# Pooling edges of a graph layer: two heads per product, sums copied out by ScalarE, adds moved

**Profile.** The page is one execution under the profiler, slowest core; times in us unless marked ns, Lnnn a source line. Parts: engine busy times, 40 slices in busy tenths (PEclk is TensorE's granted clock), DMA queues, the critical chain, the costliest instruction groups (busy, mean ns, idle before and its releaser), DMA issues. The chain is left out here.

```text
span 4177.5 us, 103073 instructions
## 1 busy us (share of the span) xinstructions
PE 3102.2 (74%) x29864; PEld 2469.4 (59%) x29865; DVE 2727.1 (65%) x8908; ACT 1906.4 (46%) x8400; POOL 2454.0 (59%) x2373
## 2 busy tenths in 40 slices
PE   3777772798888878888888888888837555555597
PEld 2554551487777647777764777776635444444575
DVE  8888886488888647788864788886432455555423
ACT  0222220387777238777732777774204122222032
POOL 1777776477777246777733677773024677777001
PEclk9655555899999989999999999999958655555599
DMA  2111003466666135666622566663117633333000
GB/s 65 52 51 32 1 1 91 157 174 194 196 196 193 58 122 162 192 193 195 194 87 97 167 194 192 197 194 104 38 48 252 77 102 102 102 102 97 26 13 18
DMA packets 209061, 493.69 MB, mean 118 GB/s; under 512 B 73145, under 2 KB 97301, under 8 KB 207880
## 3 DMA queue, kind: packets, MB, share of 16 engines
q0 software_dynamic: 149120, 429.71, 36.8%
q1 hardware_dynamic: 59799, 62.33, 4.8%
HBM read 430.59 MB, written 62.94 MB: 118 GB/s over the span
## 5 line engine op out<-in xcount | busy, mean ns | idle before, releaser
L1145 POOL DMA_INDIRECT kv<-kv_table,slot_dst x1200 | 1261.4, 1051 | 410.0 <-issue 364.0
L1283 PE MATMUL sc_ps<-ae_q,ae_kT 128*128 128x128 f32 x4992 | 642.7, 283 | 14.8 <-ACT ae_kT L1154 13.7
L1283 PEld LDWEIGHTS sc_ps<-ae_q,ae_kT 128*128 128x128 f32 x4992 | 589.5, 194 | 52.2 <-ACT ae_q L1172 13.7
L1171 ACT ACTIVATE ae_q<-qT 64x32 f32 x2496 | 567.9, 228 | 113.4 <-issue 33.7
L1198 DVE TENSOR_TENSOR totals<-totals,out_ps 128x32 f32 x2496 | 445.8, 179 | 208.5 <-DVE totals L1198 1.9
L744 POOL DMA_INDIRECT edge_records<-rec_c,idx x416 | 419.9, 1009 | 220.6 <-issue 129.0
L1267 PE MATMUL kT_ps<-ident,kv 128*128 128x128 f32 x2496 | 344.3, 281 | 263.4 <-DMA kv<-kv_table,slot_dst 237.7
L1172 ACT ACTIVATE ae_q<-qT 64x32 f32 x2496 | 529.3, 212 | 0.0
L1897 POOL DMA_INDIRECT kv<-feature_table,slot_dst x412 | 412.8, 1002 | 131.5 <-issue 125.3
L1214 DVE TENSOR_REDUCE ae_own<-sc_ps 128x64 f32<-128x1024 f32 x312 | 381.6, 1223 | 134.2 <-PE sc_ps L1283 131.2
L1154 ACT ACTIVATE ae_kT<-kT_ps 128x512 f32<-128x512 f32 x624 | 338.9, 595 | 246.6 <-PE kT_ps L1267 244.5
(11 more groups left out here) (445 smaller groups left out, 5614.6 us busy)
## 6 DMA issues: line engine op xcount, KB each, us to landing
kv<-kv_table,slot_dst POOLq DMA_INDIRECT x1248
et_w<-in_EW SPq DMA_DIRECT2D x56, 192.5 KB
expert_in<-kv SPq DMA_DIRECT2D x14, 512.0 KB, 2.6
et_xs<-expert_in SPq DMA_DIRECT2D x56, 128.0 KB, 3.5
expert_out<-et_o POOLq DMA_DIRECT2D x56, 128.0 KB, 3.6
edge_records<-rec_c,idx POOLq DMA_INDIRECT x416
kv<-feature_table,slot_dst POOLq DMA_INDIRECT x416
nodes_placed<-kv SPq DMA_DIRECT2D x12, 512.0 KB, 2.6
```

Source lines behind the costliest of these rows:

```text
L1145: pool.indirect_dma_start(kv[:, b % SETS, u, :], None, kv_d, bass.IndirectOffsetOnAxis(ap=slot_dst[:, b * BT + u:b * BT + u + 1], axis=0), ...
L1171: act.activation(q[half, k % FEW, u, e, :, 0:WL], qT[half, :, bass.ds(rows[u], WL)], ACT.Copy).then_inc(m.q_ready, 1)
L1283: last = pe.matmul(sc_ps[:, k % 2, i, :, u * HW:(u + 1) * HW], kT[:, u, i, :], q[:, k % FEW, u, :, :, :].rearrange("p e h w -> p e (h w)") ...
```

**Starting point.**

| What | Value |
|---|---|
| Median of the runs | 4189.05 us |
| The profiled execution's own time | 4179.33 us |
| Its span in the profile | 4177.5 us |
| TensorE matmul, VectorE, ScalarE, GpSimd busy in the span | 74%, 65%, 46%, 59% |
| Gathers of the pooling loop, first to last start | 3320.2 to 3857.3 us |
| TensorE clock granted in 3380 to 3860 us | 0.50 of full speed |

**Reference program.**

```python
score = a_s[:, src] + a_d[:, dst] + aw_e[:, None] * elem[None, :] + ab[:, None]
w = jnp.exp(-jax.nn.relu(score / 20.0))
dst_f = feats[:, dst]
seg = lambda vals: jax.ops.segment_sum(vals, src, num_segments=N)
pooled = jax.vmap(lambda wi, fi: seg(wi[:, None] * fi))(w, dst_f)
row_sum = jax.vmap(lambda wi: seg(wi))(w)
out = pooled / row_sum[:, :, None]
```

**Patch.**

- TensorE: one product covers two heads (a 128 x 128 tile of gathered rows by the weights of both heads, 32 columns), so that a tile has 2 products instead of 4; of each, the two diagonal blocks are used. One product with a 128 x 128 tile of ones gives all sums of weights.
- ScalarE: copies the used half of each partition half from PSUM to a new SBUF tile `gathered` (two copies a batch), two batches later, and prepares the source terms two batches ahead.
- VectorE: adds from `gathered` and not from PSUM; no adds stand between `pe_part` and `pe_low`, three stand while the exponential is taken, and five behind the weights.
- TensorE forms the scores of batch b + 1 ahead of the sums of batch b - 1.

```diff
@@ -1872,7 +1872,8 @@
         def s(name, shape, dt=F32):
             return sb("pe_" + name, shape, dt, st)
         a_src = s("a_src", (3, PFEW, BT, H, W), BF16)
-        ones, ones_f = s("ones", (3, P), BF16), s("ones_f", (P, DH))
+        ones, ones_f = s("ones", (3, P), BF16), s("ones_f", (P, P))
+        gathered = s("gathered", (P, 2, BT * HW))
         awe, ab = s("awe", (P, H)), s("ab", (P, H))
         sel = s("sel", (P, PFEW, BT, W), BF16)
         edge = s("edge", (P, PFEW, BT, H))
@@ -1884,7 +1885,7 @@
         sc_ps, out_ps = pb(st, "pe_sc", (P, 2, 512)), pb(st, "pe_out", (P, 2, 512))
         with phase(nc, "pe", "loaded", "const_ready", "turn", "src_ready", "edge_step",
                    "sel_ready", "scores_ready", "own_ready", "part_ready", "sum_ready", "low_ready", "exp_ready", "weights_ready",
-                   "sums_ready", "added", ends=(loaded,)) as (block, m):
+                   "sums_ready", "collected", "added", ends=(loaded,)) as (block, m):
 
             @block.gpsimd
             def _(pool):
@@ -1922,16 +1923,32 @@
                                            a_placed[:, bass.ds(rows[e * BT + u], WL), :].rearrange("a w h -> a h w"),
                                            ACT.Copy).then_inc(m.src_ready, 1)
 
+                def collect(b, k):
+
+                    act.wait_ge(m.sums_ready, b + 1)
+                    if after(b, 2):
+                        act.wait_ge(m.added, (b - 1) * ROW)
+                    for e in range(2):
+                        half = slice(e * DH, (e + 1) * DH)
+                        act.activation(gathered[half, k % 2, :].rearrange("p (x w) -> p x w", w=W),
+                                       out_ps[half, k % 2, :].rearrange("p (x e w) -> p x e w", e=2, w=W)[:, :, e, :], ACT.Copy).then_inc(m.collected, 1)
+
                 def step(b, n, k):
+                    if not isinstance(b, int) or b + 2 < BATCHES:
+                        sources(b + 2, (k + 2) % PSETS)
                     if not isinstance(b, int) or b + 1 < BATCHES:
-                        sources(b + 1, (k + 1) % PSETS)
                         select(b + 1, (k + 1) % PSETS)
+                    if after(b, 2):
+                        collect(b - 2, (k - 2) % PSETS)
                     act.wait_ge(m.low_ready, b + 1)
                     act.activation(ex[:, k % 2, :, :], low[:, k % 2, :, :], ACT.Exp, scale=-1.0).then_inc(m.exp_ready, 1)
                 sources(0, 0)
+                sources(1, 1)
                 select(0, 0)
                 batches(act, 0, BATCHES - 1, PSETS, step, PSETS)
                 step(BATCHES - 1, None, (BATCHES - 1) % PSETS)
+                for b in (BATCHES - 2, BATCHES - 1):
+                    collect(b, b % PSETS)
 
             @block.vector
             def _(v):
@@ -1945,11 +1962,11 @@
                 def add(b, k, rows, n):
 
                     if n == 0:
-                        v.wait_ge(m.sums_ready, b + 1)
+                        v.wait_ge(m.collected, b * 2 + 2)
                     v.wait_ge(m.added, b * ROW + n)
                     u, e = n // 2, n % 2
                     own_rows = totals[:, :, bass.ds(rows[e * BT + u], WL)]
-                    new = out_ps[:, k % 2, u * HW:(u + 1) * HW].rearrange("p (h w) -> p h w", w=W)[:, :, e * WL:(e + 1) * WL]
+                    new = gathered[:, k % 2, u * HW:(u + 1) * HW].rearrange("p (h w) -> p h w", w=W)[:, :, e * WL:(e + 1) * WL]
                     v.tensor_tensor(own_rows, own_rows, new, ALU.add).then_inc(m.added, 1)
 
                 def step(b, n, k):
@@ -1964,26 +1981,23 @@
                     v.wait_ge(loaded[k], n * (16 * BT) + 16 * BT)
                     v.tensor_tensor(part[:, j, :, :], own[:, j, :, :], feat[:, k, :, D:FROW], ALU.add).then_inc(m.part_ready, 1)
                     old = after(b, 2)
+                    v.wait_ge(m.part_ready, b + 1)
+                    v.wait_ge(m.edge_step, b * 2 + 2)
+                    v.tensor_tensor(own[:, j, :, :], part[:, j, :, :], edge[:, k % PFEW, :, :], ALU.add).then_inc(m.sum_ready, 1)
+                    v.wait_ge(m.sum_ready, b + 1)
+                    v.tensor_scalar(low[:, j, :, :], own[:, j, :, :], 1.0 / 20.0, 0.0, ALU.mult, ALU.max).then_inc(m.low_ready, 1)
                     if old:
                         bo, ko = b - 2, (k - 2) % PSETS
                         rows = tile_rows(nc, mybir.EngineType.DVE, tile_row, bo)
-                        for n8 in range(4):
-                            add(bo, ko, rows, n8)
-                    v.wait_ge(m.part_ready, b + 1)
-                    v.wait_ge(m.edge_step, b * 2 + 2)
-                    v.tensor_tensor(own[:, j, :, :], part[:, j, :, :], edge[:, k % PFEW, :, :], ALU.add).then_inc(m.sum_ready, 1)
-                    if old:
-                        for n8 in range(4, 6):
-                            add(bo, ko, rows, n8)
-                    v.wait_ge(m.sum_ready, b + 1)
-                    v.tensor_scalar(low[:, j, :, :], own[:, j, :, :], 1.0 / 20.0, 0.0, ALU.mult, ALU.max).then_inc(m.low_ready, 1)
-                    if old:
-                        for n8 in range(6, ROW):
+                        for n8 in range(3):
                             add(bo, ko, rows, n8)
                     v.wait_ge(m.exp_ready, b + 1)
                     v.wait_ge(m.sel_ready, b + 1)
                     v.tensor_tensor(wgt[:, j, :, :, :], bc(ex[:, j, :, :], 3, W), bc(sel[:, k % PFEW, :, :], 2, H),
                                     ALU.mult).then_inc(m.weights_ready, 1)
+                    if old:
+                        for n8 in range(3, ROW):
+                            add(bo, ko, rows, n8)
 
                 v.memset(ones_f[:, :], 1.0).then_inc(m.const_ready, 1)
                 v.memset(ones[:, :], 1.0).then_inc(m.const_ready, 1)
@@ -2010,22 +2024,26 @@
                 def sums(b, n, k):
                     pe.wait_ge(m.weights_ready, b + 1)
                     pe.wait_ge(loaded[k], n * (16 * BT) + 16 * BT)
+                    if after(b, 2):
+                        pe.wait_ge(m.collected, b * 2 - 2)
+                    o = out_ps[:, k % 2, :].rearrange("p (u t x) -> p u t x", t=2, x=HW)
                     for u in range(BT):
-                        for h in range(H):
-                            rows, at = slice(h % 2 * DH, (h % 2 + 1) * DH), u * HW + h // 2 * W
-                            pe.matmul(out_ps[rows, k % 2, at:at + W], feat[:, k, u, h * DH:(h + 1) * DH], wgt[:, k % 2, u, h, :], start=True, stop=True)
-                    for e in range(2):
-                        last = pe.matmul(out_ps[e * DH:(e + 1) * DH, k % 2, 0:BT * HW].rearrange("p (u x) -> p u x", x=HW)[:, :, 2 * W:HW], ones_f[:, :],
-                                         wgt[:, k % 2, :, :, :].rearrange("p u (a e) w -> p e (u a) w", e=2)[:, e, :, :], start=True, stop=True)
-                    last.then_inc(m.sums_ready, 1)
+                        for i in range(2):
+                            pe.matmul(o[:, u, 0, i * 2 * W:(i + 1) * 2 * W], feat[:, k, u, i * P:(i + 1) * P],
+                                      wgt[:, k % 2, u, 2 * i:2 * i + 2, :].rearrange("p e w -> p (e w)"), start=True, stop=True)
+                    pe.matmul(o[:, :, 1, :], ones_f[:, :], wgt[:, k % 2, :, :, :].rearrange("p u h w -> p u (h w)"),
+                              start=True, stop=True).then_inc(m.sums_ready, 1)
 
                 def step(b, n, k):
-                    scores(b, n, k)
+                    if not isinstance(b, int) or b + 1 < BATCHES:
+                        scores(b + 1, None, (k + 1) % PSETS)
                     if after(b, 1):
                         sums(b - 1, n if k else n - 1, (k - 1) % PSETS)
 
                 pe.wait_ge(m.const_ready, 2)
-                batches(pe, 0, BATCHES, 1, step, PSETS)
+                scores(0, 0, 0)
+                batches(pe, 0, BATCHES - 1, 3, step, PSETS)
+                step(BATCHES - 1, (BATCHES - 1) // PSETS, (BATCHES - 1) % PSETS)
                 sums(BATCHES - 1, (BATCHES - 1) // PSETS, (BATCHES - 1) % PSETS)
 
 
```

**Forecast.** GpSimd's gathers were taken to bound the pooling loop, 537 us in all. Saving 0 in the loop and under 1 us at the end, of 4189.05 us, gave 4187 us, range 4178 to 4195.

**Effect.** Run time stayed within half a per cent, up by 0.29%.

The changed kernel took 4198.59 us (median of 27 runs), the kernel before 4185.35 us (27 runs beside it): a ratio of 1.0029, 95% interval 1.0018 to 1.0039, so 7.5 to 16.3 us slower. The ratios here are estimates with intervals and not quotients of the two medians, which would be 1.0032. Single runs of each spread over more than that (4176.89 to 4215.64 us and 4176.69 to 4199.95 us); the profiles, of one execution of each kernel, show why it is slower.

The account below looks back on a forecast made before the run.

Parts of the forecast that it names:

- GpSimd's gathers bound the loop, and no gather waits for another engine's result: Pooling loop: 412 gathers at 1.305 us each, 537 us in all, set the pace; none waits for an older batch's sums.
- Nothing that TensorE, ScalarE or VectorE does holds GpSimd up: Pooling loop: work on the other three engines lies off the gathers' path, so the change saves 0 there.
- The median: Pooling loop before the change: gathers' median of 998 ns beside VectorE's other SBUF operations, taken to speak against slower gathers.
- The way in which it could come out slower: Pooling loop: adds reading SBUF alone compete with 412 gathers, 50 ns more each, 20 us, 4209 us; chance of slower 0.09.
- The shorter chain from landed rows to weights: Pooling loop: no adds between `pe_part` and `pe_low` shortens the chain, which only becomes longer waits for DMA; 0 saved.
- The drain: After the loop, from last gather (3857.30 us) to last add's end (3869.24 us): VectorE's work remains, 0 to 1 us saved.

**Why the prediction was wrong.**

The forecast was no change, 4187 us (4178 to 4195 us), and the kernel took 4198.59 us against 4185.35 us of the kernel before beside it, a ratio of 1.0029.

The main cause: VectorE's weights operation `pe_wgt` (128x256, both inputs in SBUF) holds back a GpSimd gather that starts 0.05 to 0.25 us behind it, and with the adds moved, it starts there in front of a gather in three batches of four. 76 of 412 gathers took 1.10 to 1.25 us instead of 1.00 us, against 13 before, and the gather loop, which nothing shortens, took 549.1 us instead of 537.1 us. With one add fewer in front of the weights the loop took 536.9 us; with one input of the weights in PSUM 535.4 us; with the move of the adds alone, made on the kernel before, 547.4 us and a ratio of 1.0031.

- **GpSimd's gathers bound the loop, and no gather waits for another engine's result: right.** The gaps between gathers were 131.4 us after and 131.5 us before.
- **"Nothing that TensorE, ScalarE or VectorE does holds GpSimd up": this is the step that failed.** It was read from the waits, and a gather that is held inside its own duration shows no wait. The signs were on the row used: median 998 ns, but a maximum of 1250 ns and a mean of 1002 ns. The median was taken as a sign that VectorE's SBUF operations leave the gathers alone, when the 13 long ones all started 0.05 to 0.25 us behind `pe_wgt`. What the runs showed in its place: held gathers alone make 11.7 of the loop's 12.0 us.
- **The way in which it could come out slower was that the adds, which now read SBUF alone, compete with the gathers, at 50 ns a gather and 4209 us.** The kind of cause was right and the operation wrong. With the adds read from SBUF and one input of `pe_wgt` in PSUM, no gather took over 1.021 us. With the adds read from SBUF but one of them moved behind the weights, the median gather is 1002 ns against 998 ns, and one that starts 0.03 to 0.05 us behind an add takes at most 1.03 us. An add passes 32 elements in each partition, `pe_wgt` 256.
- **The shorter chain from landed rows to weights gains nothing in the loop: right in itself, but it is not free.** It moved `pe_wgt` 1.10 us earlier, where a gather starts every 1.30 us. That `pe_wgt` keeps a fixed distance from the gathers was plain from VectorE's wait for each landing, and the new distance could have been computed.
- **The drain: 0 to 1 us saved was wrong.** From the last gather's start to the last add's end it went from 11.94 us to 12.85 us. Fewer products were taken for less time, and ScalarE's two copies, which stand in the drain's chain, for 0.3 us each, where they take 0.78 us together. The rows of one batch in the kernel before and after (TensorE's clock is granted at 0.50, the 1.2 GHz level, in both loops) say otherwise:

```profile
3607.63 1.90 PE L2016 MATMUL pe_out<-pe_wgt,kv 128*64 128x16 f32 x32 [2.04 <-DVE pe_wgt L1985]
```

```profile
3603.63 3.62 PE L2032 MATMUL pe_out<-pe_wgt,kv 128*128 128x32 f32 x16 [0.27 <-DVE pe_wgt L1996]
```

```profile
3862.92 0.42 DVE L1985 TENSOR_TENSOR pe_wgt<-pe_ex,pe_sel 128x256 f32<-128x256 f32 x1
...
3865.13 0.67 PE L2018 MATMUL pe_out<-pe_wgt,pe_ones_f 128*64 128x128 f32 x4
```

and after:

```profile
3890.63 0.42 DVE L1996 TENSOR_TENSOR pe_wgt<-pe_ex,pe_sel 128x256 f32<-128x256 f32 x1
...
3894.55 1.20 PE L2034 MATMUL pe_out<-pe_wgt,pe_ones_f 128*128 128x256 f32 x2
3895.78 0.78 ACT L1933 ACTIVATE pe_gathered<-pe_out 64x256 f32<-64x256 f32 x2 [3.89 <-PE pe_out L2034]
3896.69 2.46 DVE L1970 TENSOR_TENSOR pooled<-pooled,pe_gathered 128x32 f32 x8 [1.14 <-ACT pe_gathered L1933]
```

The last products end 5.12 us behind the start of `pe_wgt` (3890.63 to 3895.75 us) where 2.88 us sufficed before, then come ScalarE's two copies, for which the last adds wait. The order of the adds has a part in it too: with their move alone on the kernel before, the drain took 12.29 us. The Trainium skill ("TensorE: Matmul & The Clock Gate", Part 3: Packing small matmuls) says that small products in different tiles of the array run at the same time. This case's trace agrees: the 64-column passes start in pairs, one for each half, 0.01 us apart, with 0.11 us from pair to pair, and the 128-column passes start 0.21 us apart. The latter also have twice the moving columns (32 against 16), and no run tells the two apart.

Of the 30.7 us between the two profiled spans, 12.0 us lie in the loop, 0.9 us in the drain and 0.8 us behind it. The other 17.0 us lie ahead of the loop's first gather, in code that did not change, and the totals don't bear them out as a cost of the change: over the profiles of the six kernels that gather starts between 3320.2 and 3337.2 us; the changed kernel with two adds in front of the weights has it at 3336.9 us, yet over its ten runs its ratio is at most 1.0023 by the interval, 9.6 us, and the one with the exponentials in PSUM, which has all the rest of the change, has it at 3324.0 us. That none of the 17.0 us is a cost of the change is not shown.

**What to carry to other kernels.**

- Where GpSimd's gathers set the pace, look at how long each takes and not only at what it waits for. A mean above the median, or a maximum well above it, in the duration of a gather can be a hold by another engine; to see it, list the gathers by their start against VectorE's large operations with two SBUF inputs.
- When one engine waits once a cycle for another, the phase between them is locked, and moving small work ahead of or behind a large operation changes who collides with whom. Moving one more add behind the weights took the long gathers away here (2 of 412 left), and so did keeping one input of the large operation in PSUM (none left), which does not depend on the phase.
- Fewer products are not less TensorE time: two 64-column products of 16 columns on the two halves of the array were cheaper (32 passes in 1.90 us) than one of 128 by 32 columns of which half is thrown away (16 passes in 3.62 us).

**What the runs showed of the hardware.**

- The hold goes both ways. In the changed kernel nine `pe_wgt` took 0.45 to 0.50 us instead of 0.42 us, and the nearest gather started between 0.01 us ahead and 0.04 us behind each of them; those that started 0.05 us or more behind were held themselves.
- The attention loop ahead of the pooling loop has the same loss at a larger size, before and after: its gathers meet VectorE's `hid<-ae_att,ae_sel`, 0.69 us long, two in a row and from SBUF alone. Two rows of the kernel before:

```profile
1700.98 1.29 DVE L1245 TENSOR_TENSOR hid<-ae_att,ae_sel 128x512 f32<-128x512 f32 x2
...
1701.05 1.50 POOL L1145 DMA_INDIRECT kv<-kv_table,slot_dst  x1 [0.31 <-issue]
```

- There 207 of 1200 gathers are over 1.05 us, 62.0 us in sum, in the profile before, and 232, 72.2 us, after. The gathers' busy time in that loop went from 1261.4 to 1271.4 us with the same code, and is 1259.3 to 1274.5 us over the six profiles. So 10 us of the 17.0 us ahead of the pooling loop are again held gathers. Whether they fell so by chance or by the change is not shown: the three profiles with 1271.4 to 1274.5 us are of the changed kernel, of it with two adds in front of the weights and of it with the old order of the adds, and the three with 1259.3 to 1262.2 us of the kernel before, of it with the adds moved and of the changed kernel with the exponentials in PSUM. Such phases may also be part of what makes single runs of one kernel differ by 20 us and more; that is a guess, and what sets the phase there stays open.
